# TensorE adds x1 by an identity round into the last convolution, its ten rounds spread over the taps, and GpSimd issues the join ahead of x

## The edit

ScalarE no longer writes x1 and the bias into the accumulator. TensorE multiplies x1 by a 64 x 64 identity (`eye`, fp32) in a round numbered -1, which also opens the accumulator in place of the zeros, and `finish` adds the bias. The ten rounds lie at taps 1 to 8, and at most two at one tap. On GpSimd three of the six additions change place: the addition of product 8 and that of the two partial sums come at the head of `fold_rest`, ahead of the wait for the join, and the join of the next unit is issued before the DMA of x. On ScalarE `square` comes before `negated`; on VectorE `prelu` moves from behind product 2 to behind product 7, the leaky step from 5 to 6, and `inverse` and `norm_filter` from 6 to 5.

```diff
         sel = sbuf("sel", [128, TAPS, 128], bf16)
-        zeros = sbuf("zeros", [128, HR * W], bf16)
+        eye = sbuf("eye", [128, C])
         swbd = sbuf("swbd", [128, SROW])
...
         wide_ready, products, added = sem("wide_ready"), sem("products"), sem("added")
-        leaky_done, opened, seeded = sem("leaky_done"), sem("opened"), sem("seeded")
+        leaky_done = sem("leaky_done")
         conv1_done, fin_ready = sem("conv1_done"), sem("fin_ready")
...
             def add(dst, a, b):
...
-            def fold_last(j):
+            def fold_first(j):
                 p = [prod[:, j % 2, k] for k in range(TAPS)]
...
                 add(p[6], p[6], p[7])
+            def fold_rest(j):
+                p = [prod[:, j % 2, k] for k in range(TAPS)]
                 until(pool, products, j, TAPS, 9)
...
                 add(p[6], p[6], p[8])
-            def fold_rest(j):
-                p = [prod[:, j % 2, k] for k in range(TAPS)]
+                until(pool, added, j, ADDS, 3)
+                add(p[4], p[4], p[6])
                 until_of_two(pool, joined, j, 16)
                 add(p[2], p[2], p[3])
-                until(pool, added, j, ADDS, 3)
-                add(p[4], p[4], p[6])
                 if there(j - 2):
...
             def turn(j):
...
                     fold_rest(j - 1)
+                if there(j):
+                    fold_four(j)
                 if there(j + LEAD + 1):
...
                 if there(j):
-                    fold_four(j)
-                    fold_last(j)
+                    fold_first(j)
...
                 nc.scalar.activation(ident[:, :], ident_f[:, :], ACT.Copy).then_inc(setup_ready, 1)
+                for lo, hi in HALVES:
+                    nc.scalar.activation(eye[lo:hi, :], ident_f[lo:hi, lo:hi], ACT.Copy)
                 nc.scalar.activation(sel[:, :, :], sel_f[:, :, :], ACT.Copy).then_inc(setup_ready, 1)
...
             def sign_turn(s):
...
                 until(act, products, j - RING + 1, TAPS, TAPS)
-                until(act, seeded, j - RING, 1, 1)
+                until(act, conv1_done, j - RING, 1, 1)
                 nc.scalar.activation(x1[:, slot, q * ROWS + 1:q * ROWS + ROWS + 1, 1:W + 1], xin[:, j % 2], ACT.Relu,
...
                     until_of_two(act, out_stored, j - 2, 32)
-                nc.scalar.activation(fin[:, j % 2].rearrange("p t h w -> p t (h w)"), acc[:, :, 0:HR * W], ACT.Copy).then_inc(fin_ready, 1)
-            def seed(j):
-                slot, q = place(j)
-                until(act, opened, j, 1, 1)
-                for t, (lo, hi) in enumerate(HALVES):
-                    for g, (olo, ohi) in enumerate(HALVES):
-                        top = q * ROWS + 1 + HR * g
-                        i = nc.scalar.activation(acc[olo:ohi, t, 0:HR * W].rearrange("p (r w) -> p r w", r=HR),
-                                                 x1[lo:hi, slot, top:top + HR, 1:W + 1], ACT.Identity,
-                                                 bias=par[lo:hi, NPAR - 1:NPAR])
-                i.then_inc(seeded, 1)
+                nc.scalar.activation(fin[:, j % 2].rearrange("p t h w -> p t (h w)"), acc[:, :, 0:HR * W], ACT.Identity,
+                                     bias=P_BIAS2).then_inc(fin_ready, 1)
             def hidden(i):
...
                     finish(j - 3)
+                if there(a - 1):
+                    square(a - 1)
                 if there(a):
                     negated(a)
-                if there(j - 2):
-                    seed(j - 2)
-                if there(a - 1):
-                    square(a - 1)
                 if there(j + 1):
...
             def clear():
-                nc.vector.memset(zeros[:, :], 0.0)
                 link(nc.vector.memset(cw1r[:, :, :], 0.0))
...
             def count_turn(s):
...
                     else:
-                        until(dve, added, j - 2, ADDS, {2: 6, 3: 4, 4: 6, 5: 1, 6: 5, 7: 2, 8: 3}[k])
+                        until(dve, added, j - 2, ADDS, {2: 6, 3: 5, 4: 6, 5: 1, 6: 4, 7: 2, 8: 3}[k])
                 until(dve, wide_ready, j, TAPS, k + 1)
...
                         product(j, k)
-                    if k == 2 and ahead:
-                        prelu(a)
                     if k == 4 and normed:
                         sum_squares(a - 1)
-                    if k == 6 and normed:
+                    if k == 5 and normed:
                         inverse(a - 1)
+                    if k == 5 and normed:
                         norm_filter(a - 1)
+                    if k == 6 and there(j - 1):
+                        leaky(j - 1)
+                    if k == 6 and cf:
+                        cf_deviation((j + 1) // PER)
                     if k == 7 and normed:
                         rest_part(a - 1)
+                    if k == 7 and ahead:
+                        prelu(a)
+                    if k == 7 and cf:
+                        cf_inverse((j + 1) // PER)
                     if k == 8 and normed:
                         low_part(a - 1)
-                    if k == 6 and a % PER == PER - 1 and ahead:
+                    if k == 8 and a % PER == PER - 1 and ahead:
                         sum_image(a // PER)
-                    if k == 6 and cf:
-                        cf_deviation((j + 1) // PER)
-                    if k == 5 and there(j - 1):
-                        leaky(j - 1)
-                    if k == 7 and cf:
-                        cf_inverse((j + 1) // PER)
                     if k == 8 and cf:
...
-            def open_acc(j):
-                if there(j - 1):
+            def conv1(j, d):
+                slot, q = place(j)
+                if d < 0:
                     until(pe, fin_ready, j - 1, 1, 1)
-                for t, (lo, hi) in enumerate(HALVES):
-                    for olo, ohi in HALVES:
-                        i = nc.tensor.matmul(acc[olo:ohi, t, 0:HR * W], zeros[lo:hi, 0:C], zeros[lo:hi, :], start=True, stop=False)
-                i.then_inc(opened, 1)
-            def conv1(j, d):
                 if d == 0:
                     until(pe, leaky_done, j, 1, 1)
-                    until(pe, seeded, j, 1, 1)
                 for t, (lo, hi) in enumerate(HALVES):
                     for g, (olo, ohi) in enumerate(HALVES):
-                        i = nc.tensor.matmul(acc[olo:ohi, t, 0:HR * W], w2t[lo:hi, d, :],
-                                             z[lo:hi, j % 2, HR * g:HR * g + HR, d:d + W], start=False, stop=d == FW - 1)
+                        top = q * ROWS + 1 + HR * g
+                        i = nc.tensor.matmul(acc[olo:ohi, t, 0:HR * W], eye[lo:hi, :] if d < 0 else w2t[lo:hi, d, :],
+                                             x1[lo:hi, slot, top:top + HR, 1:W + 1] if d < 0 else
+                                             z[lo:hi, j % 2, HR * g:HR * g + HR, d:d + W], start=d < 0, stop=d == FW - 1)
                 if d == FW - 1:
...
-            CONV = {3: (0,), 4: (1, 2), 5: (3,), 6: (4, 5), 7: (6,), 8: (7, 8)}
+            CONV = {1: (-1,), 2: (0,), 3: (1, 2,), 4: (3,), 5: (4,), 6: (5, 6,), 7: (7,), 8: (8,)}
             def turn(j):
...
                         spatial_rows(a - 1, 0, HR)
-                    if k == 1 and late:
-                        open_acc(j - 2)
                     if k == 1 and normed:
...
```

## The program it belongs to

```python
# layer 0: sign of (x + b0), 3x3 convolution with scaled +-1 weights, batch norm, residual, PReLU
out = conv(binary(x + b0), scale * sign(w))                 # 3x3, 64 -> 64
out = (out - mu) * rsqrt(var + 1e-5) * gamma + beta + x + b1
x   = where(out > 0, out, alpha * out) + b2                 # called x1 in the kernel

# layer 1: nine taps, each weighted by pixel and by channel, then a 1x9 convolution
s  = filter_norm(einsum('bchw,tc->bthw', x, sw) + sb, axis=1)      # one weight a tap and pixel
cf = filter_norm(hidden_layer(x.mean((2, 3))), axis=2)             # one weight a tap and channel
xp = pad(x, 1)
out = 0
for idx in range(9):
    i, j = idx // 3, idx % 3
    out = out + xp[:, :, i:i+H, j:j+W] * s[:, idx:idx+1] * cf[:, :, idx, None, None]
a = where(out >= 0, out, 0.1 * out)
return x + conv(a, w2, padding=(0, 4)) + b2                        # 1x9, 64 -> 64
```

## Baseline

| what | value |
|---|---|
| median of three runs | 4571.31 us |
| the profiled execution's own time | 4565.79 us |
| its span | 4564.0 us |
| TensorE (PE) busy | 3816.3 us, 84% |
| GpSimd (POOL) busy | 3547.4 us, 78% |
| VectorE (DVE) busy | 3275.7 us, 72% |
| ScalarE (ACT) busy | 2080.9 us, 46% |
| DMA of `prod` in the chain that ended last | 48% of the span |
| granted TensorE clock, mean | 0.815 |

### Its profile

One profiled execution on the slowest core, in us unless ns is written; L12 is line 12 of the kernel. 1 busy time (PEld: TensorE's weight loads), 2 busy tenths in 40 slices (PEclk: granted clock), 3 DMA queues, 4 the chain that ended last, 5 costly groups with the idle time before them and its releaser, 6 DMA issues.

```text
span 4564.0 us, 94801 instructions
## 1 busy us (share of the span) xinstructions
PE 3816.3 (84%) x39110; PEld 1888.2 (41%) x39110; DVE 3275.7 (72%) x4470; ACT 2080.9 (46%) x3591; POOL 3547.4 (78%) x2284
## 2 busy tenths in 40 slices
PE   7998488888888888888888888888888888888887
PEld 4666334333433334434343343443333333333333
DVE  5666477777777777777777777777777777777775
ACT  7998334434434444444443444443444434443432
POOL 4222288888888888888888888888888888888887
PEclk9999577888778787787877877878888888878888
DMA  9998455555556555555555555555655555555543
GB/s 306 374 370 324 75 109 119 115 112 117 121 110 123 115 114 123 110 119 118 115 123 111 118 117 111 118 119 112 121 114 113 123 111 117 118 112 112 121 98 86
DMA packets 221838, 623.69 MB, mean 137 GB/s; under 512 B 38400, under 2 KB 124448, under 8 KB 221408
## 3 DMA queue, kind: packets, MB, share of 16 engines
q0 software_dynamic: 83040, 360.38, 41.6%
q1 hardware_dynamic: 138368, 257.26, 17.7%
HBM read 257.86 MB, written 154.14 MB: 90 GB/s over the span
## 4 chain that ended last, share of the span: by engine, by line
DMA 56%; POOL 30%; issue 7%; PE 3%; ACT 2%; DVE 1%; SPq 0%; POOLq 0%; ACTq 0%; DVEq 0%
DMA prod<-prod 48%; POOL prod L359 21%; POOL xin L350 5%; POOL z L359 4%; DMA prod<-in_x 3%; DMA conv_sums<-prod 3%; PE banks L869 2%; DMA xin<-in_x 1%; PE banks L791 1%; ACT prod L416 1%; ACT x L407 1%; ACT banks L514 0%; DVE col L642 0%; ACT xin L449 0%; DVE prod L720 0%
## 5 line engine op out<-in xcount | busy, mean ns | idle before, releaser
L359 POOL TENSOR_TENSOR prod<-prod 128x896 f32<-128x896 f32 x1120 | 2563.5, 2449 | 566.3 <-DMA prod<-prod 525.1
L720 DVE SCALAR_TENSOR_TENSOR prod<-x,cfn,banks 128x896 f32<-128x896 f32 x2016 | 2295.8, 1143 | 753.3 <-PE banks L848 717.6
L869 PE MATMUL banks<-z,w2t 64*64 64x448 f32 x16128 | 2254.2, 666 | 147.0 <-ACT banks L514 146.1
L869 PEld LDWEIGHTS banks<-z,w2t 64*64 64x64 f32 x16128 | 731.9, 164 | 987.5 <-issue 924.5
L848 PE MATMUL banks<-ut,sel 54*64 54x448 bf16 x8064 | 901.0, 428 | 268.8 <-DVE prod L720 267.0
L848 PEld LDWEIGHTS banks<-ut,sel 54*64 54x64 bf16 x8064 | 285.2, 120 | 920.3 <-DVE prod L720 519.9
L487 ACT ACTIVATE us<-banks 112x144 bf16<-112x144 f32 x224 | 65.5, 292 | 1216.3 <-DVE banks L692 1216.3
L514 ACT ACTIVATE banks<-x,par 64x448 f32<-64x448 f32 x896 | 567.5, 633 | 57.1 <-PE banks L858 42.0
L823 PEld LDWEIGHTS banks<-swbd,x 128*112 128x112 f32 x3584 | 447.6, 201 | 126.2 <-issue 126.2
L359 POOL TENSOR_TENSOR z<-prod 128x896 f32<-128x896 f32 x224 | 468.9, 2094 | 34.0 <-POOL prod L359 3.0
L823 PE MATMUL banks<-swbd,x 128*112 128x18 f32 x3584 | 492.6, 274 | 0.0
(11 more groups left out here) (125 smaller groups left out, 2108.4 us busy)
## 6 DMA issues: line engine op xcount, KB each, us to landing
prod<-prod POOLq DMA_DIRECT2D x224, 896.0 KB, 10.1
prod<-in_x SPq DMA_DIRECT2D x224, 448.0 KB, 5.8
xin<-in_x POOLq DMA_DIRECT2D x448, 224.0 KB, 4.9
out<-fin SPq DMA_DIRECT2D x448, 224.0 KB, 5.8
conv_sums<-prod POOLq DMA_DIRECT2D x224, 224.0 KB, 5.3
iin<-conv_sums SPq DMA_DIRECT2D x224, 224.0 KB, 2.5
fin<-in_L_conv_w SPq DMA_DIRECT2D x2, 144.0 KB, 10.2
z<-in_L_conv_w POOLq DMA_DIRECT2D x2, 144.0 KB, 8.6
```

The lines of the kernel that those rows point to most:

```text
L359: nc.gpsimd.tensor_tensor(dst, a, b, ALU.add).then_inc(added, 1)
L720: nc.vector.scalar_tensor_tensor(prod[:, j % 2, k], x1[:, slot, q * ROWS + k // K:q * ROWS + k // K + ROWS, k % K:k % K + W], cfn[:, slot, ...
L869: i = nc.tensor.matmul(acc[olo:ohi, t, 0:HR * W], w2t[lo:hi, d, :], z[lo:hi, j % 2, HR * g:HR * g + HR, d:d + W], start=False, stop=d == F ...
```

## Timing with the edit

The edit cost 12.1% of the run time.

The changed kernel took 5117.8 us, the median of four runs (5112.13 to 5118.83), where the kernel before took 4567.53 us beside it: a ratio of 1.1205 with a 95% interval of 1.1184 to 1.1226. It is 12% slower. The forecast was 5% faster.

What follows compares the result with a forecast made beforehand. The prediction took a 17.74 us join loop through GpSimd as the second stage's bound, then TensorE's 16.2 us plus half a microsecond of waits, 16.7 us. Saving 1.04 us in 224 turns, 233 us, gave 4335 us, range 4150 to 4510.

Steps and rivals of the forecast that it cites:

- The join loop of 17.74 us: Second stage, through GpSimd and the join: 17.74 us from one join to the next, falling to some 14.5 us.
- TensorE's 15.4 us a turn become 16.2: Second stage: TensorE loses the zeros, 0.4 us, and gains one fp32 round, 1.16 us, at the same clock, 0.79.
- a turn 16.7 with waits: Second stage: TensorE's 16.2 us plus half a microsecond of waits that can't be filled.
- the sum: Second stage: 17.74 - 16.7 = 1.04 us less in each of 224 turns, 233 us, so about 4335 us.
- each engine's own work in a turn: Second stage, the next bound: GpSimd 15.2 us, VectorE 13.1 us, TensorE 15.4 us before and about 16.2 us after.
- half a microsecond of waits: Second stage: waits in a turn that can't be filled, added to TensorE's 16.2 us.
- VectorE's 13.1 us a turn: Second stage: VectorE's own work in a turn, read from 200 us that hold 11.3 turns.
- a possible gain (4100 us): Second stage: if TensorE's rounds overlap better in even order, GpSimd's 15.2 us a turn with small waits give 4100 us.
- The strongest way to the other side: Second stage: TensorE's clock at 0.70 makes a turn 18.3 us, the kernel about 4700 us; chance of slower overall 0.08.
- GpSimd's 15.2 us a turn: Second stage: GpSimd's busy time, of which it loses nothing; with small waits it gives 4100 us.

## Review

### Why the forecast was wrong

The main cause of the 12%: the moves within VectorE's order and TensorE's rounds, not the identity round and not GpSimd's order. A tap is the place k in a turn. With the identity round and GpSimd's new order kept, and the leaky step, prelu and the nine z rounds put back at their old taps, the kernel took 4268.9 us, 6.5% less than the kernel before beside it (4562.6 us); the three moves then cost 849 us. Moving the leaky step from tap 5 to tap 6 there took it to 4967.3 us; the even rounds on top to 4995.5; prelu at tap 7 to the 5117.8 us of the change. By the other way, from the kernel of 4280.6 us that has VectorE's whole old order, prelu at tap 7 took it to 4616.3 us, the even rounds (with the norm's move) to 5002.4, and the leaky step to 5117.8.

- **"The join loop of 17.74 us bounds the kernel, and the change takes it away."** Right. DMA has 6% of the chain that ended last where it had 56%, and TensorE and VectorE 77%. But GpSimd's new order alone brought only 57 us: x then landed later, ScalarE waited 2.6 us a turn for it and TensorE 2.3 us a turn for ScalarE's `seed`. With the identity round, which does away with `seed`, the gain became usable: 4512.3 to 4280.6 us.
- **"TensorE's 15.4 us a turn become 16.2, and a turn 16.7 with waits; 4335 us."** For the identity round and GpSimd's order by themselves the number is near: the kernel with both, VectorE's old order and the old rounds took 4280.6 us, 1.3% less. That closeness is partly luck. TensorE was busy 14.8 us a turn there and not 16.2, since its clock rose to 0.86 where the sum kept 0.79, and it idled 1.8 us a turn and not 0.5; a turn took 16.6 us.
- **"What binds next is each engine's own work in a turn, and half a microsecond of waits."** This is the step that failed for the change as a whole. In the change TensorE is busy 16.8 us a turn, near the 16.2 of the sum, but it stands idle 3.8 us, where the sum had 0.5 (means over 2000 us). The sum took VectorE's 13.1 us a turn as room and gave no price to the order in which that work is done; the moves of prelu and the leaky step were not in it, and the rounds' even order stood there only as a possible gain (4100 us). TensorE and VectorE are tied by two buffers of spread weights and by `low_part`, on which the next spatial rows wait. The changed order gathers VectorE's long operations at taps 5 to 8 and TensorE's rounds at taps 1 to 3, beside the spatial rows. A turn is then the sum of a VectorE stretch (product 4 to the end of `low_part`, 9.5 us) and a TensorE stretch (spatial rows to round 2, 10.9 us), with neither engine full: 66% and 81% busy.
- **What the clock adds.** With the very same instructions, the kernel of 4268.9 us has TensorE busy 14.4 us a turn and idle 2.2, at a mean clock of 0.90 over 2000 us; the change has the 16.8 and 3.8, at 0.75. Of the 4 us a turn between them more than half is TensorE's own work at the lower clock, the rest idle time.
- **The leaky step at tap 6.** Behind product 6 it begins after GpSimd has started its addition of products 4 and 5, which waits for product 5 only. It then ends 0.95 us after that addition: 1.83 us on the whole run of the change, 2.57 us with prelu early, against 1.08 us at tap 5. This move alone cost 698 us where prelu and the rounds stood at their old taps.
- **prelu at tap 7.** At tap 2 it lies where VectorE waits for TensorE anyway (1.4 us a turn in the change, between products 2 and 3). At tap 7 it stands ahead of `low_part`; alone it raised TensorE's wait there from 1.0 to 2.1 us a turn and cost 336 us.
- **The even rounds.** With prelu early and the leaky step late they cost 28 us (one run each). With prelu late and the leaky step early the kernel took 5002.4 us with them and 4616.3 without (the norm's place differs too, which by itself moved the kernel of 4280.6 us to 4268.9). With all ten rounds, the identity round too, at taps 3 to 8 the change took 4738.8 us, 379 us less. So the three moves do not add up: either of the moves of the leaky step and prelu, alone, costs hundreds of us, and undoing one of them with the rest in place gave back only 115 us (leaky step) or 122 us (prelu). How the loss is shared depends on the others; that was not resolved further.
- **"The strongest way to the other side: the denser order lowers the clock to 0.70."** The side came true, not the reason. The mean clock over 200 us fell from 0.79 to 0.76 with TensorE less busy, not denser: each turn it falls behind an idle stretch. In the two fastest kernels, where TensorE did the most work per microsecond, it rose to 0.87 and 0.90.
- **"GpSimd's 15.2 us a turn" as the next floor.** The forecast of 4100 us for that case was not reached. In the kernel of 4268.9 us GpSimd is busy 95% of 2000 us, 15.8 us of a turn of 16.6: little is left to gain there without less work or shorter additions on GpSimd.

### What to carry to other kernels

When the loop that bounds a kernel is removed, the engines' busy times give only a lower bound for what comes next; read from the timeline where each engine waits for the other within a turn, and price each moved operation by the stretch it leaves and the stretch it enters. Put side work where its engine waits anyway, and keep it out of the stretch at whose end the other engine stands. Try the parts of such a change one by one: here two of them together were a gain of 6%, hidden under reorderings that made the kernel 20% longer.

### What the runs showed of the hardware

**VectorE and GpSimd.** An operation of VectorE with two SBUF inputs that is reached well inside an addition of GpSimd ends a fixed time after that addition, as if it had waited for the end. In the change the leaky step began 0.68 to 1.61 us into an addition in 215 of 224 turns, and each time it ended 0.95 or 0.96 us after it. One of them, and prelu in the same turn with the addition that it meets, the first of four (timeline: start us, us, engine):

```profile
2409.60 2.25 POOL L359 TENSOR_TENSOR prod<-prod 128x896 f32<-128x896 f32 x1
...
2409.93 1.14 DVE L709 SCALAR_TENSOR_TENSOR prod<-x,cfn,banks 128x896 f32<-128x896 f32 x1
...
2410.99 1.82 DVE L716 SCALAR_TENSOR_TENSOR z<-z 128x896 f32<-128x896 f32 x1
...
2414.01 3.14 POOL L359 TENSOR_TENSOR prod<-prod 128x896 f32<-128x896 f32 x1 [2.16 <-DVE prod L709]
2414.07 1.14 DVE L667 SCALAR_TENSOR_TENSOR x<-x,col,xin 128x896 f32<-128x896 f32 x1
```

The addition ends at 2411.85, the leaky step at 2412.81. The product (L709), whose second tensor input lies in PSUM, runs under the same addition in its usual 1.14 us. Prelu has two SBUF inputs too, and by the record it begins 0.06 us after GpSimd's addition; yet it takes its usual 1.14 us and the addition 3.14 instead of 2.09. That is so in 214 of 224 turns. So a start this close does not tell which of the two goes first, and prelu costs GpSimd 1 us a turn in the change. Where the leaky step clearly begins first, GpSimd pays as well. In the kernel of 4280.6 us:

```profile
2428.71 1.08 DVE L716 SCALAR_TENSOR_TENSOR z<-z 128x896 f32<-128x896 f32 x1
2428.88 2.95 POOL L359 TENSOR_TENSOR prod<-prod 128x896 f32<-128x896 f32 x1
```

The Trainium skill, "GPSIMD Engine Reference", Key points, says that GpSimd shares its SBUF interfaces with VectorE, with contention for VectorE instructions with two SBUF inputs. The traces agree; in them one of the two waits for the whole of the other, which costs the leaky step 0.75 us a turn in the change and 1.5 us in the worst order.

**The clock after an idle time.** Each turn of the change repeats the same pattern: TensorE nearly idle for 4 us (2412.7 to 2416.7), then busy throughout, and yet at half clock for 9 us more (to 2425.6). The same instructions, from the first spatial rows to the spread for product 2, took 5.8 us there (2417.49 to 2423.30) and 3.4 us (2410.60 to 2414.00, where the chain passes from the spread to product 2) in a turn of the 4268.9 us kernel whose chain shows the spatial rows at full clock:

```profile
2410.60 0.89 PE banks L813 x8
...
2412.70 0.91 PE banks L852 x8
2413.61 0.39 PE banks L838 x4
```

There too the clock falls in the turn, but behind the spatial rows and for less of it: the mean over 2412 to 2420 us is 0.79.

The Trainium skill, "TensorE: Matmul & The Clock Gate", section "What's actually happening", has the clock set by how busy TensorE has been recently, activity releasing the throttle; the runs agree in direction, with a mean over 2000 us of 0.75 in the kernel that idles most and 0.90 in the one whose turns have no such gap. The busy share by itself does not rank them: with prelu alone at tap 7 TensorE was busy 88% of 2000 us at a clock of 0.78, and in the kernel of 4268.9 us 87% at 0.90.
